# Flamingo block with a routed expert stage: one packed register load per page, weights in four tensors, token low halves on VectorE, maxima turned ahead of the scores

**Trace summary.** One profiled execution on the slowest core, in us unless ns is written; L12 is line 12 of the kernel. 1 busy time (PEld: TensorE's weight loads), 2 busy tenths in 40 slices (PEclk: granted clock), 3 DMA queues, 4 the chain that ended last, 5 costly groups with the idle time before them and its releaser, 6 DMA issues. The chain is left out here.

```text
span 1722.2 us, 46263 instructions
## 1 busy us (share of the span) xinstructions
PE 1339.9 (78%) x16924; PEld 976.7 (57%) x16924; DVE 1312.4 (76%) x2731; ACT 1227.6 (71%) x2099; POOL 946.3 (55%) x1166
## 2 busy tenths in 40 slices
PE   1799999847776766764899999999868528888886
PEld 0577777624444444443666666666668426666664
DVE  7799999847888888886789999999827815555553
ACT  1799999878787788761888888888757415555553
POOL 1465655427777787783333334343314757776775
PEclk9999999989999999996999999999956669999999
DMA  9400000090000000000000000000001222222210
GB/s 315 126 4 4 3 4 4 3 286 1 1 1 1 1 1 1 1 1 19 2 3 3 3 3 18 24 22 21 3 1 51 95 82 81 77 79 78 80 54 20
DMA packets 64218, 67.88 MB, mean 39 GB/s; under 512 B 14091, under 2 KB 59663, under 8 KB 64016
## 3 DMA queue, kind: packets, MB, share of 16 engines
q1 hardware_dynamic: 54208, 47.96, 9.4%
q0 software_dynamic: 7440, 17.06, 2.8%
q10 hardware_dynamic: 2368, 0.02, 0.1%
HBM read 35.14 MB, written 32.88 MB: 39 GB/s over the span
## 5 line engine op out<-in xcount | busy, mean ns | idle before, releaser
L775 ACT ACTIVATE a_exp<-a_score_t 128x1024 f32<-128x1024 f32 x256 | 263.3, 1028 | 38.8 <-PE a_score_t L566 37.9
L1160 POOL TENSOR_TENSOR b_hidden<-b_hidden,b_shifted 128x508 f32<-128x508 f32 x128 | 161.8, 1264 | 118.0 <-DVE b_hidden L1010 117.8
L840 POOL TENSOR_TENSOR a_split<-ctx,a_split 128x256 f16<-128x256 f32 x64 | 43.0, 672 | 271.0 <-ACT a_split L794 271.0
L1167 POOL TENSOR_TENSOR b_hidden<-b_hidden,b_scales 128x512 f32<-128x512 f32 x128 | 168.3, 1319 | 2.3 <-ACT b_scales L1142 2.3
L941 PE MATMUL b_hid<-b_x_turned,w1t 128*128 128x512 f16 x512 | 138.3, 395 | 26.6 <-DVE b_hidden L1010 23.3
L697 DVE TENSOR_REDUCE a_neg_max<-a_score 128x8 f16<-128x1024 f32 x128 | 155.9, 1218 | 2.5 <-PE a_score L551 1.9
L694 DVE TENSOR_REDUCE a_maxes<-a_score 128x8 f32<-128x1024 f32 x128 | 155.4, 1214 | 0.2
L1345 PE MATMUL e_bank<-e_wt,e_turned 128*128 x1092 | 151.1, 280 | 0.1
L806 ACT ACTIVATE a_k_turned<-a_turn 128x1024 f16<-128x1024 f16 x128 | 130.7, 1021 | 5.6 <-PE a_turn L601 5.6
L1010 DVE SCALAR_TENSOR_TENSOR b_hidden<-b_hid,taps,b_hidden 128x508 f32<-128x508 f32 x128 | 94.7, 740 | 51.8 <-ACT b_shifted L1122 51.8
L963 PE MATMUL b_peaks<-ident,b_hidden 128*128 128x128 f32 x512 | 84.0, 288 | 57.5 <-ACT b_hidden L1102 49.0
(11 more groups left out here) (244 smaller groups left out, 3978.2 us busy)
## 6 DMA issues: line engine op xcount, KB each, us to landing
e_rows<-blank SPq DMA_DIRECT2D x1, 12012.0 KB, 38.7
e_page<-e_rows SPq DMA_DIRECT2D x91, 132.0 KB, 2.1
x<-in_x SPq DMA_DIRECT2D x3, 2048.0 KB, 18.5
ctx<-in_ctx SPq DMA_DIRECT2D x1, 4096.0 KB, 26.9
a_q_turned<-a_neg_max_t SPq DMA_DIRECT2D x256, 2.0 KB
ctx<-in_ctx SPq DMA_DIRECT2D x1, 3072.0 KB, 16.4
a_exp<-in_L_ffn_w SPq DMA_DIRECT2D x2, 1024.0 KB, 9.0
x<-in_x SPq DMA_DIRECT2D x1, 1536.0 KB, 16.1
```

Source lines behind the costliest of these rows:

```text
L775: nc.scalar.activation(exp32[:, u % 2, 2 * p:2 * p + 2, :], score_t[:, :].rearrange("p (g n) -> p g n", g=2), ACT.Exp, scale=DH ** -0.5 / ...
L1160: nc.gpsimd.tensor_tensor(dst, dst, shifted[:, c % 2, :].rearrange("p (t k) -> p t k", k=P)[:, :, 0:P - 1], ALU.add).then_inc(conv_ok, 1)
L1167: nc.gpsimd.tensor_tensor(h, h, scales[:, (u - back) % 2, :], ALU.mult).then_inc(mult_ok, 1)
```

**Timings so far.**

| what | value |
|---|---|
| time, median of 3 runs (lowest to highest) | 1724.06 us (1722.15 to 1724.6) |
| time of the profiled execution | 1723.98 us |
| its span in the profile | 1722.2 us |
| busy share: TensorE / VectorE / ScalarE / GpSimd | 78% / 76% / 71% / 55% |
| granted TensorE clock, mean | 0.939 of full speed |
| first and last start of the page loop's token turns | 1404.7 and 1703.4 us |

**Task.**

```python
x = x + jnp.tanh(g_xattn[0]) * _L0_xattn_ref(_layernorm(x), ctx_1024, ctx_1024)
x = x + jnp.tanh(g_ffn[0]) * _L0_ffn_ref(_layernorm(x), w1, conv_w, conv_b, w2)
x = x + jnp.tanh(g_xattn[1]) * _L1_xattn_ref(_layernorm(x), ctx_1024, ctx_1024, Wq, Wk, Wv)
x = x + jnp.tanh(g_ffn[1]) * _L1_ffn_ref(_layernorm(x), gate_weight, bias, gate_proj, up_proj, down_proj)

# x and ctx_1024: (64, 128, 256) float32

def _L1_xattn_ref(q, k, v, Wq, Wk, Wv):         # 16 heads of 16
    qp, kp, vp = (relu(einsum('bnd,od->bno', t, W)) for t, W in ((q, Wq), (k, Wk), (v, Wv)))
    A = softmax(16 ** -0.5 * einsum('bqhd,bkhd->bhqk', qh, kh))
    return einsum('bhqk,bkhd->bqhd', A, vh).reshape(B, N, -1)

def _L1_ffn_ref(hidden_states, ...):            # 8 experts in 4 groups, 2 chosen of 2 groups, I = 128
    topk_idx, topk_weight = _gate(xf, gate_weight, bias)
    y = jnp.zeros_like(xf)
    for e in range(8):
        combine_w = jnp.where(topk_idx == e, topk_weight, 0.0).sum(-1)
        g, u = xf @ gate_proj[e].T, xf @ up_proj[e].T
        y = y + combine_w[:, None] * (silu(g) * u @ down_proj[e].T)
    return y
```

**Change tried.** In the page loop the two experts' offsets of a page are packed into one number, and TensorE's queue loads it once and takes it apart with shifts and masks. The load of page s + 1 stands behind the second products of step s; before, two loads of page s stood ahead of its token turns. The turned weights lie in four tensors for the first products and two for the second. The low halves of the tokens are made by VectorE and no longer by GpSimd. In the second attention TensorE turns the maxima ahead of the first scores of the step, and VectorE takes the statistics behind the copy of the maxima, one step later.

```diff
@@ -50,6 +50,7 @@
 PR = 8
 ROW = D + 8
 WEIGHT, TOKEN, FIRST = D + 2, D + 4, D + 5
+PACK = 11
 CONSTS = 13 + EXPERTS + CLASSES
 WS = 32.0
 XS = 64.0
@@ -352,7 +353,7 @@
     L = layer
     scale = WS if layer else 1.0
     TL, SL, EL, VL = (n + L for n in (1, 2, 3, 4)) if layer else (1, 2, 3, 5)
-    FL, STATS = VL + 1, VL + (2 if layer else 3)
+    FL, STATS = VL + 1, VL + 3
     last_lag = STATS
     moved = MOVED[layer]
     unit = scale * scale if layer else -1.0
@@ -642,12 +643,12 @@
                     if run_exps and not layer:
                         reach(pe, q_copied, min(i - TL, TILES))
                         turn_maxima(i - EL, uE)
-                    if run_scores:
-                        do_scores(i - SL, uS, 0)
                     if run_exps and layer:
                         if inside(i - 2, TILES):
                             reach(pe, ql_ok, i - 1)
                         turn_maxima(i - EL, uE)
+                    if run_scores:
+                        do_scores(i - SL, uS, 0)
                     if run_project:
                         turn_split(i - 1, (u - 1) % UNROLL)
                     scores_t_pass(0)
@@ -720,6 +721,8 @@
                     if run_exps:
                         reach(dve, m_turn, i - (EL - 1))
                         nc.vector.tensor_copy(neg_max_t[:, uE % 2, :], neg_turned).then_inc(m_copied, 1)
+                    if layer and inside(i - STATS, TILES):
+                        take_stats(i - STATS)
                     if run_project:
                         reach(dve, s_turn, i)
                         reach(dve, kv_proj, i - 2)
@@ -755,8 +758,6 @@
                                                        in1=k_stack[:, (u - 1) % 2, :, 0, :], op0=ALU.max, op1=ALU.subtract).then_inc(kl_ok, 1)
                     if not layer and run_fin:
                         divide(i - FL, uF)
-                    if layer and inside(i - STATS, TILES):
-                        take_stats(i - STATS)
 
                 if layer:
                     write_steps(step, UNROLL, TILES, last_lag)
@@ -1197,8 +1198,8 @@
 
         banks = [ctx.enter_context(nc.psum_tensor(f"e_bank{n}", [P, 512], F32)) for n in range(8)]
 
-        wt = sb("wt", [P, 2, DC, EXPERTS * 2 * P], F16)
-        down_t = sb("down_t", [P, 2, EXPERTS * D], F16)
+        wt = [[sb(f"wt{part}{c}", [P, EXPERTS * 2 * P], F16) for c in range(DC)] for part in range(2)]
+        down_t = [sb(f"down_t{part}", [P, EXPERTS * D], F16) for part in range(2)]
         bias = m.router_bias
         res_gate = sb("res_gate", [P, 1])
         tri, ones = sb("tri", [P, P], F16), sb("ones", [P, P], F16)
@@ -1212,8 +1213,8 @@
         def turned_to(n, part, c):
 
             if n < 2:
-                return wt[:, part, c, :].rearrange("p (e w k) -> p e w k", e=EXPERTS, w=2)[:, :, n, :]
-            return down_t[:, part, :].rearrange("p (e c k) -> p e c k", e=EXPERTS, c=DC)[:, :, c, :]
+                return wt[part][c][:, :].rearrange("p (e w k) -> p e w k", e=EXPERTS, w=2)[:, :, n, :]
+            return down_t[part][:, :].rearrange("p (e c k) -> p e c k", e=EXPERTS, c=DC)[:, :, c, :]
 
         normed = sb("normed", [P, NR, 2 * D])
         turned32 = sb("turned32", [P, 2, 2, DC, P])
@@ -1336,6 +1337,11 @@
                                                        m.ident16[:, :])
                     last.then_inc(in_turn, 1)
 
+                def load_experts_of(g):
+                    pe.wait_ge(page_in[g % PR], 16 * (g // PR + 1))
+                    both = pe.value_load(page[0:1, g % PR, FIRST:FIRST + 1].bitcast(I32))
+                    chosen[g] = [both & ((EXPERTS - 1) * D), (both >> PACK) & ((EXPERTS - 1) * D)]
+
                 def first_products(g, chosen):
                     pe.wait_ge(in_copied, g + 1)
                     reach(pe, acts_ok, g - 1)
@@ -1343,7 +1349,7 @@
                         for d in range(DC):
                             for k in range(TOP):
                                 last = nc.tensor.matmul(both_ps[g % 2][:, k * D:(k + 1) * D], turned[:, g % 2, part, d, :],
-                                                        wt[:, wpart, d, bass.ds(chosen[k], D)], start=(n == 0 and d == 0 and k == 0),
+                                                        wt[wpart][d][:, bass.ds(chosen[k], D)], start=(n == 0 and d == 0 and k == 0),
                                                         stop=(n == 2 and d == DC - 1), skip_group_check=True)
                     last.then_inc(both_ok, 1)
 
@@ -1363,21 +1369,21 @@
                     for n, (part, wpart) in enumerate(terms):
                         for k in range(TOP):
                             last = nc.tensor.matmul(out_ps[g % 2][:, 0:D], a_turned[:, g % 2, part, k, :],
-                                                    down_t[:, wpart, bass.ds(chosen[k], D)], start=(n == 0 and k == 0),
+                                                    down_t[wpart][:, bass.ds(chosen[k], D)], start=(n == 0 and k == 0),
                                                     stop=(n == 2 and k == TOP - 1))
                     last.then_inc(down_ok, 1)
 
                 chosen = {}
+                load_experts_of(0)
                 for s in range(PAGES + 3):
                     if inside(s, PAGES):
-                        pe.wait_ge(page_in[s % PR], 16 * (s // PR + 1))
-                        chosen[s] = [pe.value_load(page[0:1, s % PR, FIRST + k:FIRST + k + 1].bitcast(I32), min_val=0, max_val=(EXPERTS - 1) * D)
-                                     for k in range(TOP)]
                         turn_tokens(s)
                     if inside(s - 1, PAGES):
                         first_products(s - 1, chosen[s - 1])
                     if inside(s - 3, PAGES):
                         second_products(s - 3, chosen[s - 3])
+                    if inside(s + 1, PAGES):
+                        load_experts_of(s + 1)
                     if inside(s - 2, PAGES):
                         turn_acts(s - 2)
 
@@ -1444,7 +1450,9 @@
                     then(nc.vector.tensor_scalar(total[:], total[:], 1e-20, WS, ALU.add, ALU.mult))
                     then(nc.vector.reciprocal(total[:], total[:]))
                     then(nc.vector.tensor_tensor(weights, weights, total[:, :, None].broadcast_to([P, CT, TOP]), ALU.mult))
-                    then(nc.vector.tensor_scalar(here[:, :, FIRST - D:FIRST - D + TOP].bitcast(I32), pair[:], float(D), None, ALU.mult))
+                    then(nc.vector.scalar_tensor_tensor(out=pair[:, :, 0], in0=pair[:, :, 1], scalar=float(2 ** PACK), in1=pair[:, :, 0],
+                                                        op0=ALU.mult, op1=ALU.add))
+                    then(nc.vector.tensor_scalar(here[:, :, FIRST - D].bitcast(I32), pair[:, :, 0], float(D), None, ALU.mult))
 
                 counted = place_ps[:, CT * CLASSES:(CT + 1) * CLASSES]
                 need = scan[:, 0, 16:]
@@ -1526,7 +1534,12 @@
                     nc.vector.scalar_tensor_tensor(out=x, in0=out_ps[g % 2][:, 0:D], scalar=res_gate[:, 0:1], in1=x,
                                                    op0=ALU.mult, op1=ALU.add).then_inc(sum_ok, 1)
 
+                def low(g):
+                    dve.wait_ge(high_ok, g + 1)
+                    nc.vector.tensor_tensor(parts[:, g % 2, 1, :], centred[:, g % 2, :], parts[:, g % 2, 0, :], ALU.subtract).then_inc(low_ok, 1)
+
                 centre(0)
+                low(0)
                 for s in range(PAGES + 4):
                     if inside(s, PAGES):
                         copy_tokens(s)
@@ -1534,6 +1547,8 @@
                         centre(s + 1)
                     if inside(s - 4, PAGES):
                         add_input(s - 4)
+                    if inside(s + 1, PAGES):
+                        low(s + 1)
                     if inside(s - 1, PAGES):
                         activate(s - 1)
 
@@ -1634,7 +1649,7 @@
                 const(nc.gpsimd.tensor_copy(experts[:], number[:, 0:EXPERTS]), 5)
                 const(nc.gpsimd.iota(number[:], pattern=[[P, TILES]], base=0, channel_multiplier=1), 6)
                 const(nc.gpsimd.tensor_copy(extra[:, :, TOKEN - D].bitcast(I32), number[:]), 7)
-                const(nc.gpsimd.memset(extra[:, :, ROW - D - 1:ROW - D], 0.0), 8)
+                const(nc.gpsimd.memset(extra[:, :, FIRST + 1 - D:ROW - D], 0.0), 8)
                 const(nc.gpsimd.memset(hot[:, CT:CT + 1, :], 0.0), 9)
                 const(nc.gpsimd.memset(scan[:], 0.0), 10)
                 const(nc.gpsimd.memset(end[:], 0.0), 11)
@@ -1655,10 +1670,6 @@
                     for t in range(j * CT, (j + 1) * CT):
                         nc.gpsimd.indirect_dma_start(rows_in, bass.IndirectOffsetOnAxis(ap=index[:, t:t + 1], axis=0), m.rows_sb[:, t, :], None).then_inc(scattered, 16)
 
-                def low(g):
-                    pool.wait_ge(high_ok, g + 1)
```

(5 more changed lines are left out.)

**After the run.** The edit saved 3.9% of the run time.

The kernel after takes 1653.69 us (median of 4 runs, 1652.01 to 1656.07) against 1723.11 us for the kernel before on the same chip: a ratio of 0.9609 with a 95% interval of 0.9592 to 0.9625.

The account below looks back on a forecast made before the run. TensorE was taken to bound the page loop, with queue idle time at the register loads; 41 us saved there, 0 us in the second attention and about 1 us lost in the router gave 1683 us, range 1662 to 1708 us.

Parts of the forecast that it names:

- TensorE's idle time of 0.66 us a page: Page loop: TensorE idles 0.66 us for "issue" ahead of the token turns, where the two register loads stand.
- How much of the gap would go: Page loop: halved loads, the remaining one behind 18 long matmuls, remove 0.45 of 0.70 us a page, 41 us.
- the low half on VectorE was only a cost: Page loop: moving it costs VectorE perhaps 0.4 us a page, against 0.73 us idle ahead of one operation alone.
- TensorE's own 2.7 us as the next limit: Page loop: TensorE's own work of about 2.7 us a page is the next limit, not undercut by VectorE's added work.
- Second attention, 0 us forecast: Second attention: its loop contains the turned maxima and first scores in either order, statistics fill another pause; 0 us.
- About 1 us lost in the router's extra operation: Router: its extra operation was expected to lose about 1 us.
- The other side, 1733 us with the gap only moved: Page loop: gap moves ahead of activation turns, VectorE's extra operation delays activations 0.1 us a page; 1733 us; slower 0.09.

**Why the prediction was wrong.**

The main cause of the 69 us (1723.1 to 1653.7 us): a page of the expert loop takes 2.66 instead of 3.32 us, because two limits that lay close together fell at once, TensorE's queue held up by two bounded register loads, and a loop through VectorE and GpSimd of up to 3.2 us. 59.7 of the 71.9 us between the spans come from there, 9.5 us from the second attention.

- **That TensorE's idle time of 0.66 us a page was its queue's, at the two loads: right.** The two loads alone moved behind the second products gave 1720.1 us, ratio 0.9993, and the idle time moved with them. With one packed load in their place it went.
- **How much of the gap would go (0.45 of 0.70 us a page, 41 us): the step that failed.** A page became 0.66 us shorter, which is the idle time ahead of the token turns in full, and the page loop 59.7 us. The forecast counted loads, two against one, and put the rest of its hope in the new place. It didn't see that the bounds cost more than the second load: the kernel with bounds has two more instructions a page than the one with masks. With two masked loads for the packed one the kernel after took 1670.6 us, 17 us more, and with bounds on them 1701.5 us, another 31 us. The place itself brought nothing: with the single load back ahead of the token turns it took 1651.7 us. So the forecast's reason, a queue further ahead behind 18 long matmuls, isn't what the gain is made of.
- **That the low half on VectorE was only a cost, which its idle time would absorb: it was absorbed, but the move was also a condition of the gain.** With the packed and moved load alone TensorE's queue no longer stood in the way, but the page stayed at 3.06 us (1695.6 us): the loop from token turns over copy, centring, high half and GpSimd's low half had become the limit, with VectorE's centring drawn out from 0.40 to 1.19 us on most pages. With only the tokens' low half put back on GpSimd the kernel after took 1688.5 us. On the kernel before, the same move is worth nothing (ratio 1.0001). In the page loop the packed and moved load is worth 24 us alone, the low half 0 us alone, and the whole change 60 us: each takes away one of two limits that lay close together. The forecast read 0.73 us of idle time on VectorE, and not how long the loop through it was.
- **TensorE's own 2.7 us as the next limit: the number came out, 2.66 us.** That it is the array's floor isn't shown: with two bounded loads in the kernel after, the 12 first products were followed by the next group 1.31 us after their start (median), in the kernel after itself 1.53 us.
- **What draws centring out.** On a drawn-out page it starts under GpSimd's scatter, and GpSimd's next operation, the activations' low half, follows within 0.02 us; centring ends 0.16 us behind that one. With the two low halves exchanged between the engines, so that GpSimd has nothing right behind the scatter, centring takes 0.47 us (median) and the page 2.69 us (1657.7 us), although GpSimd's low half of the tokens is in the loop. That it is a shared path which one of them holds is not shown here. The Trainium skill, page "SBUF — State Buffer", section "SBUF: two separate sides", says that VectorE in a two-port mode and GpSimd exclude each other for a whole instruction; the trace agrees as far as centring's end follows the end of a GpSimd operation, by 0.12 us or by 0.16 us. That a waiting centring also lets GpSimd's next operation go first, as on the pages with 1.19 us, the page's sentence does not say. Whether centring is in that mode was not tested: a form that takes every second element, meant to leave it, ran just as fast undisturbed (404 ns).
- **Second attention, 0 us forecast: wrong, 9.5 us.** The loop was read rightly (TensorE's work up to the turned split, VectorE's copy and first maximum, and back), and it does hold both groups, the first scores and the turn of the maxima, in either order. But their order changes its length: the group behind the value matmuls starts 1.02 us after them if it is the scores, and 0.90 us if it is the turn of the maxima. With only that order back the kernel took 1661.5 us, with only the statistics' place back 1652.8 us. With the turned split moved ahead of the first scores, which takes these out of the loop, the kernel took 1641.2 us, which shows that the loop bounds the tile. Why the order changes the 1.02 us is not shown.
- **Four tensors for the weights:** no term in the forecast, rightly: with the weights back in one tensor each 1654.5 us.
- **About 1 us lost in the router's extra operation:** no run takes it by itself; the 2.7 us of gain outside the page loop and the second attention hide it.
- **The other side, 1733 us with the gap only moved:** the gap did only move in the two kernels that kept the bounded loads and moved them, but neither lost time (1720.1 us; 1701.5 us with everything else as after).

The range ended at 1662 us because it was worked out from the page loop's gap alone, for which the forecast itself gave 1661 us if all of it went. The gap in full, 59.7 us from 1723.1, is 1663.4 us and would have stayed inside; with the second attention wholly as before the kernel after took 1662.7 us. It is the attention's 9.5 us on top that lie outside.

**What to carry to other kernels.**

When an engine's queue is the limit, look at what each line puts into it, not at the number of lines: here the bounds of two register loads cost 31 us, the second load in place of a shift 17 us. Before a limit's idle time is taken as the gain, close the loop of waits behind it (turns, copy, centring, halves, turns) and sum it too; a change that is worth nothing alone may be what lets another pay. And where one engine's order is free, try it: here a short turn of 128 rows between value matmuls of 32 columns and scores of 64 rows was worth 9 us, and taking the scores out of the loop of waits another 12 us.

**What the runs showed of the hardware.**

- A VectorE operation of 0.40 us (128x256, float32) took 1.19 us when it started under GpSimd's scatter (1.00 us) with another GpSimd operation (0.69 us) right behind: in the kernel after with the low half put back, 61 of 91 ended 0.15 to 0.17 us behind that second one. Without a second one, in the kernel with the two low halves exchanged, 61 of 91 ended 0.11 to 0.13 us behind the scatter.
- Not each one in that position is drawn out. With masks for bounds and the low half on VectorE, centring took 1.18 us on one page (start at 1499.63 us) and 0.44 us on the next (1502.67 us), both starting 0.7 us after the scatter, with the next operation 0.03 us behind it. What tips it is not shown.
- The drawn-out state lasts for many pages: the kernel with the packed and moved load ran stretches of 11 pages in 30 us and stretches of 9. That the drawn-out page brings the next one into the same position would explain it; it was not tested.
- The other way round it is mild: GpSimd's low half of the activations mostly took 0.81 us in the kernel after, where it follows centring's start by 0.12 us, against 0.69 us in the kernel before.
- Behind 32 value matmuls of 32 columns, matmuls of 64 rows start 0.12 us later than one turn of 128 rows does. Why was not tried.
